# Destination rows of the first graph layer: one 4-byte product in place of two F32R products of halves

## The diff under test

The one-hot matrix is kept as plain float32, and the look-up is one float32 product with `rows` itself, whose 272 columns it streams all (the 8 source scores among them, which nothing reads). The destination scores are then read from columns 264 to 271 of the product. The two tensors of parts and the four VectorE operations that made them are gone; `rows` lives on through the loop.

```diff
-def edge_scores(k, rows, d_high, d_low, encoder, alpha, kept, spilled):
+def edge_scores(k, rows, own, encoder, alpha, kept, spilled):
...
-        turned = sb("turned", [P, 2, G, P], F32R)
+        turned = sb("turned", [P, 2, G, P])
...
-                    pe.matmul(p_dst[:, u % 2, 0:w], of, d_high[:, b, :].rearrange("p a d -> p (a d)"),
-                              start=True, stop=False)
-                    pe.matmul(p_dst[:, u % 2, 0:w], of, d_low[:, b, :].rearrange("p a d -> p (a d)"),
-                              start=False, stop=True).then_inc(dst_ready, 1)
+                    pe.matmul(p_dst[:, u % 2, 0:w + H], of, own[:, b, :].rearrange("p a d -> p (a d)"),
+                              start=True, stop=True).then_inc(dst_ready, 1)
...
-                    dve.tensor_tensor(prod[:, :, per], s_rows[u][:, D:w], p_dst[:, u % 2, D:w], ALU.add)
+                    dve.tensor_tensor(prod[:, :, per], s_rows[u][:, D:w], p_dst[:, u % 2, w:w + H], ALU.add)
...
-            d_high = tb("d_high", [P, NT, w], F32R)
-            d_low = tb("d_low", [P, NT, w], F32R)
+            rows = tb("rows", [P, NT, D + 2 * H0])
...
                 store(k, (nodes(t["rows0"]), rows[:, :, 0:w]))
-
-                def work(dve):
-                    dve.tensor_copy(d_high[:, :, 0:D], rows[:, :, 0:D])
-                    dve.tensor_copy(d_high[:, :, D:w], rows[:, :, w:w + H0])
-                    dve.drain()
-                    dve.tensor_tensor(d_low[:, :, 0:D], rows[:, :, 0:D], d_high[:, :, 0:D].bitcast(F32), ALU.subtract)
-                    dve.tensor_tensor(d_low[:, :, D:w], rows[:, :, w:w + H0], d_high[:, :, D:w].bitcast(F32),
-                                      ALU.subtract)
-                on_vector(k, work)
-            edge_scores(k, t["rows0"], d_high, d_low, encoder, alpha, kept,
+            edge_scores(k, t["rows0"], rows, encoder, alpha, kept,
```

More of the change, by code:

```diff
@@ L1864, in layer0_gnn @@
                 xn = ub("xn", [P, NT, D])
-                rows = ub("rows", [P, NT, D + 2 * H0])
                 load(k, (vec[:, 0, :], ins["L0_gnn_a_src"].rearrange("h d -> (h d)").partition_broadcast(P)),
```

## The program it belongs to

```python
h = (x @ W.T).reshape(n, H, D)
h_src = h[src]
h_dst = h[dst]
alpha = einsum('ehd,hd->eh', h_src, a_src) + einsum('ehd,hd->eh', h_dst, a_dst)
enc = relu(edge_attr @ edge_W.T + edge_b).reshape(-1, H, D)
alpha = alpha + sum(enc * h_dst, axis=-1)
```

## The kernel as it stood

| | |
|---|---|
| median of the timed runs | 8316.63 us |
| the profiled execution, its own time | 8320.84 us |
| its span in the profile | 8319.0 us |
| mean granted TensorE clock over the span | 0.771 of full speed |
| busy: PE / PEld / DVE / ACT / POOL | 6102.4 / 4680.1 / 4220.2 / 2325.1 / 3597.4 us |
| loop over the tiles in `edge_scores` | from about 1030 to about 1725 us of the span |
| look-ups, L1525 and L1527 | 464 each, 269.9 and 195.8 us busy |
| encodings, L1512 | 464, 268.6 us busy |

### Profiler output for the unedited kernel

The page is one execution under the profiler, slowest core; times in us unless marked ns, Lnnn a source line. Parts: engine busy times, 40 slices in busy tenths (PEclk is TensorE's granted clock), DMA queues, the critical chain, the costliest instruction groups (busy, mean ns, idle before and its releaser), DMA issues. The chain is left out here.

```text
span 8319.0 us, 149249 instructions
## 1 busy us (share of the span) xinstructions
PE 6102.4 (73%) x31753; PEld 4680.1 (56%) x31754; DVE 4220.2 (51%) x13132; ACT 2325.1 (28%) x7201; POOL 3597.4 (43%) x3531
## 2 busy tenths in 40 slices
PE   4555299956529992799965666659788869989598
PEld 3443166633317882577754444438788747768365
DVE  7766477777644443577774555535210133320422
ACT  0112144421111110288853444411100022210221
POOL 1777266647727774355535777738000000000000
PEclk9665555569859996899985555569889869999599
DMA  7652176646502221366631110022699800043000
GB/s 293 237 225 44 33 189 185 185 99 132 109 2 21 11 11 7 103 195 196 196 96 25 12 12 12 12 23 11 154 223 219 198 12 12 8 119 82 22 1 15
DMA packets 995628, 778.11 MB, mean 94 GB/s; under 512 B 340419, under 2 KB 908280, under 8 KB 988720
## 3 DMA queue, kind: packets, MB, share of 16 engines
q1 hardware_dynamic: 770704, 513.92, 22.1%
q0 software_dynamic: 217088, 226.12, 14.4%
q10 hardware_dynamic: 7568, 34.80, 1.0%
HBM read 546.95 MB, written 229.91 MB: 93 GB/s over the span
## 5 line engine op out<-in xcount | busy, mean ns | idle before, releaser
L2271 POOL DMA_INDIRECT matrix<-cell x752 | 1209.8, 1609 | 340.8 <-issue 227.4
L2369 PE MATMUL p_hid<-xT_f,w 128*128 128x320 f32 x2560 | 711.5, 435 | 35.4 <-DMA wo<-in_L_ffn_W_dram 24.0
L2369 PEld LDWEIGHTS p_hid<-xT_f,w 128*128 128x128 f32 x2560 | 485.6, 191 | 234.7 <-issue 42.8
L2073 POOL DMA_INDIRECT kv_rows<-keyval,rec x464 | 444.4, 958 | 374.1 <-DVE vd L2227 232.9
L1481 POOL DMA_INDIRECT s_rows<-rows,rec x464 | 446.1, 961 | 300.0 <-DMA rec<-records 127.3
L1005 PE MATMUL bank<-ident,staged 128*128 128x128 f32 (+4 forms) x775 | 211.9, 347 | 472.2 <-POOL staged L991 471.7
L333 POOL DMA_INDIRECT records<-rec,place x416 | 429.7, 1033 | 267.6 <-DVEq L529 136.5
L2386 PE MATMUL p_out<-wo_high,hid_low 128*128 128x256 f32 x1600 | 484.4, 303 | 43.2 <-DVE y_f L2451 29.4
L2387 PE MATMUL p_out<-wo_low,hid_high 128*128 128x256 f32 x1600 | 452.9, 283 | 0.0
L2388 PE MATMUL p_out<-wo_high,hid_high 128*128 128x256 f32 x1600 | 452.5, 283 | 0.0
L1005 PEld LDWEIGHTS bank<-ident,staged 128*128 128x128 f32 (+4 forms) x775 | 125.6, 180 | 564.6 <-issue 545.9
(11 more groups left out here) (498 smaller groups left out, 16827.5 us busy)
## 6 DMA issues: line engine op xcount, KB each, us to landing
stripe<-matrix SPq DMA_DIRECT2D x125, 1600.0 KB
matrix<-zero SPq DMA_DIRECT2D x50, 1600.0 KB
spilled<-s_rows SPq DMA_DIRECT2D x464, 128.0 KB
h_rows<-spilled SPq DMA_DIRECT2D x464, 128.0 KB
records<-rec ACTq DMA_DIRECT2D x1, 33984.0 KB
rec<-records SPq DMA_DIRECT2D x116, 288.0 KB
matrix<-cell POOLq DMA_INDIRECT x752
feat<-in_edge_attr_dram SPq DMA_DIRECT2D x26, 448.0 KB
```

The source lines that it names most:

```text
L2073: pool.indirect_dma_start(kv_rows[:, u % 4, v, :], None, keyvals, bass.IndirectOffsetOnAxis(ap=field(u, v, REC_SRC, 1).bitcast(I32), axis=0))\
L2271: pool.indirect_dma_start(k.matrices[m], bass.IndirectOffsetOnAxis(ap=cell[:, u, where:where + 1], axis=0), cell[:, u, what:what + 1].bitc ...
L2369: done = pe.matmul(p_hid[:, qs, z, 0:half], w[s][n][:, kc, c * P:(c + 1) * P], rhs, start=(kc == 0), stop=(kc == inc - 1))
```

## Expected

With TensorE and VectorE both nearly full in the loop, it took 8316.6 - 11 - 6 = 8300 us without a clock rise, 8316.6 - 11 - 20 = 8286 us with one, and predicted 8299 us, range 8277 to 8312.

## On the chip

The kernel now needs 1.6% more time.

The kernel takes 8453.99 us (median of four runs, 8445.69 to 8464.14) against 8318.06 us of the kernel before in the same comparison: a ratio of 1.0162, 95% interval 1.0144 to 1.0179. It is 136 us slower. The profiled execution has a span of 8446.1 us, 127.1 us more than before.

What follows compares the result with a forecast made beforehand.

Steps and rivals of the forecast that it cites:

- the preparation goes away: Ahead of the loop: the four VectorE operations, alone on the path between store and first fetch, vanish, saving 11 us, called sure.
- one float32 product of 264 columns takes 780 ns at most: In the loop's look-up: 780 ns taken as another float32 product's half-clock time, giving an estimated 0.79 us for 272 columns.
- the operand comes to VectorE no earlier: In the loop: the new look-up, estimated at 0.79 us against 0.80 us for the F32R pair, delivers VectorE's operand no earlier.
- TensorE gains 0.02 us a tile: In the loop's 464 tiles: TensorE gains some 0.02 us a tile, 0 to 10 us in all.
- TensorE and VectorE are both nearly full: In the loop: both engines nearly full, so little gain is certain; VectorE's waits for the look-up total only 18.8 us.
- float32 look-ups might bring the clock up: In the loop, 4 chances in 10: TensorE stops setting the pace, saving 18.8 us and a little more; kernel 8286 us.
- The slower case: In the loop: unhidden float32 weight load adds 0.05 us a tile, 23 us, less 11: 8329 us; slower by over 0.2%: 0.07.

## Afterwards

### Why the prediction was wrong

The main cause of the slower kernel: the single float32 product takes TensorE four passes' worth of cycles over its columns, where the two F32R products took two. At half clock the look-up grew from 0.73 to 1.20 us, 464 times. TensorE, which had a slack of some 36 us in the loop (a third F32R product brought 102 us of work and cost 66 us), became what VectorE waits for: VectorE's waits for it rose from 18.8 to 215.1 us and the loop from 701.5 to 851.2 us, against 11.4 us gained ahead of it. Two runs show that it is this time. With the float32 product over half of its columns the look-up took 0.75 us, the loop 704.0 us and the kernel 8309.5 us, less than the 8322.0 us of the kernel before beside it. With four F32R products in place of the float32 one the look-up took 1.18 us and the loop 857.2 us, with no float32 operand in it; that kernel was 155 us slower than the one before beside it on another chip.

Point by point:

- That the preparation goes away, for 11 us, was right. From the store of the rows to the first fetch of the loop it is 12.3 us in place of 23.7 us.
- That one float32 product of 264 columns takes 780 ns at most, and one of 272 columns therefore 0.79 us at half clock, is the step that failed; the product took 1.20 us. The prediction read it from another float32 product of the kernel before, and its row gives the duration of one matmul of the trace: the row says "x928" in a loop over 464 tiles. Each float32 product of the source is carried out as two matmuls with two weight loads. The prediction did not divide the count by the number of tiles. Read so, it gives at half clock two streams of 272 x 2 / 1.2 GHz = 0.45 us each; with the 0.29 us around them that the F32R look-up showed (0.73 less two streams of 0.22 us), an estimate of 1.20 us, which is what was measured.
- That the operand comes to VectorE no earlier, and that TensorE gains 0.02 us a tile, hung on this step: the operand came 0.47 us later, and TensorE lost 0.47 us a tile.
- That TensorE and VectorE are both nearly full was right, and it is why the error was paid for. Of the 701.5 us of the loop before, TensorE was busy 650.9 us; VectorE was busy 513.9 us, and 121 us more went by in waits for its own results. The rows of both loops, before and after (columns: the stretch, its length, busy us of PE, PEld, DVE, ACT and POOL with their instructions, granted clock, DMA share, GB/s):

```profile
1026.64:1728.11 701.47, 650.89 (x1972) 425.01 (x1972) 513.88 (x1508) 282.51 (x813) 446.09 (x464) 0.50 0.70 182
```

```profile
1017.11:1868.31 851.20, 824.49 (x1972) 407.18 (x1972) 518.80 (x1508) 281.73 (x812) 446.93 (x464) 0.54 0.56 150
```

  With the low product left out the loop still took 691.2 us, so TensorE had cost it little. A third F32R product, 0.22 us a tile or 102 us in all, cost 66 us in the loop, and what came on top of that was paid nearly in full (a fourth, another 102 us, 90 us).
- That float32 look-ups might bring the clock up, with 4 chances in 10, came true in part: it was 0.54 of full speed on average over the loop where it had been 0.50. At full clock a look-up takes 0.66 us, faster than the F32R pair at half clock with its 0.73 us, and TensorE waits between look-ups. But the clock did not hold, as the timeline of the kernel after shows:

```profile
1408.12 0.73 PE L1525 MATMUL p_dst<-rows_g,turned 128*128 x2
1408.78 0.38 PE L1512 MATMUL p_enc<-encoder_g,attrT 64*128 64x256 f32 x1
...
1415.13 0.38 PE L1512 MATMUL p_enc<-encoder_g,attrT 64*128 64x256 f32 x1
1417.40 0.72 PE L1525 MATMUL p_dst<-rows_g,turned 128*128 x2 [1.89 <-issue]
1418.05 0.58 PE L1512 MATMUL p_enc<-encoder_g,attrT 64*128 64x256 f32 x1
...
1420.87 1.27 PE L1525 MATMUL p_dst<-rows_g,turned 128*128 x2
```

  The granted clock of the kernel after ahead of, in and behind this stretch, columns as above:

```profile
1398.00:1407.00 9.00, 9.00 (x25) 4.87 (x25) 5.47 (x16) 3.04 (x9) 4.14 (x5) 0.50 0.47 129
1408.00:1417.00 9.00, 6.48 (x24) 3.18 (x23) 6.85 (x20) 3.44 (x10) 4.91 (x6) 1.00 0.65 181
1418.50:1428.00 9.50, 9.50 (x26) 4.90 (x25) 5.44 (x16) 3.78 (x11) 5.51 (x6) 0.50 0.64 164
```

  Once TensorE is ahead it waits, here 1.89 us, and behind the wait the encoding is back at its 0.58 us and the matmuls of a look-up at 1.27 us. What the clock gave back in the whole loop is small, by an estimate some 15 us: where it stood at half level 81 tiles took 150 us, which makes 859 us for 464 tiles, and from the first score to the last they took 843 us.
- The slower case was named with 0.05 us more a tile for an unhidden weight load, and 8329 us, and any slower kernel had a chance of 7 in 100. Its direction was right and its cause not: the time that the columns take grew, and by 0.47 us a tile.

The Trainium skill, "FP8 and Floating Point Precision", section "TensorE Precision Notes", says that true FP32 takes "4 passes through PE array", of the high and low parts with each other. The traces agree in the time: 4 x 136 / 1.2 GHz = 0.45 us went with 136 columns, in two matmuls of two cycles a column each. A further F32R product cost 0.22 us for 264 columns at 1.2 GHz, one cycle a column. Two F32R products with the parts of one operand were therefore cheaper than the float32 product.

### What to carry to other kernels

Divide the count of a row by the number of times that the source runs the line before taking its duration for the operation's: here a float32 matmul stands as two records and costs four cycles a column, an F32R one stands as one record and costs one cycle a column. When one operand is a one-hot matrix, exact in any format, two F32R products with the high and the low part of the other operand do the work in half of the cycles (0.73 against 1.20 us a look-up here), for 11.4 us of preparation. In a loop where TensorE and VectorE are both close to setting the pace, saved TensorE time is worth little (10 us of some 100 here), and added time is paid for nearly whole as soon as the small slack is gone.

### What the runs showed of the hardware

- Being busy did not bring TensorE to full clock. With four F32R products a look-up its records leave no gap for 800 us and it stayed at 0.50 throughout, as the first of these rows shows, columns as above; with the float32 product of 272 columns, in the second row, it reached 0.54 on average although it was less busy. A float32 operand alone did not raise the clock either: with the float32 product of 136 columns, in the third row, it stayed at 0.50.

```profile
1040.00:1840.00 800.00, 800.00 (x2729) 591.64 (x2728) 485.68 (x1419) 265.49 (x763) 429.52 (x443) 0.50 0.55 151
```

```profile
1030.00:1840.00 810.00, 789.21 (x1896) 390.30 (x1896) 496.94 (x1447) 270.47 (x781) 432.23 (x450) 0.54 0.56 152
```

```profile
1012.79:1716.80 704.01, 656.96 (x1972) 424.93 (x1972) 515.25 (x1509) 282.90 (x813) 446.68 (x464) 0.50 0.70 181
```

  The Trainium skill, "TensorE: Matmul & The Clock Gate", Part 1, describes a half clock by default that activity releases. Here 800 us of unbroken busy time in the profile did not release it, and there the measurement decides. Why the float32 product of 272 columns did is open.
- A further F32R product in a row with the same weights cost 0.22 us, its columns alone, though it has a weight load of its own, recorded with 0.33 us. In the records that load lies wholly within the time of the product before it (with three products a look-up, 1400.92 to 1401.25 in the 0.42 us from 1400.92).
